# A router on raw tokens in four column tiles behind the attention, and statistics behind each addition

## The diff under test

Layer 0's feed-forward: the statistics of layer 1's queries are made tile by tile behind each addition, and no longer in one pass. Layer 1's attention branch: six pairs of raw tokens are turned after the last weighted sum, two more after the last output projection, through four PSUM banks; the router runs on them with its weights (scaled once at the start of the kernel) as the stationary operand, 32 columns wide, one column tile for each 512 tokens; the scores are copied, turned back and corrected for mean and scale on VectorE. The normalised rows and the residual are made on ScalarE, and stored in the order rows, then output. The two normalisations become one set of small operations. The experts' weights are loaded in three transfers, one at the last query block's start and two after the last weighted sum. The table of each tile's expert is made after the slots are known, and the weight table after the first up product.

```diff
-        wdT = region(E * DC * 2 * HID, E * 4 * D).rearrange("p (e r n) -> p e r n", e=E, r=4)
+        wdT = region(Q0, E * 4 * D).rearrange("p (e r n) -> p e r n", e=E, r=4)
...
+                if l:
+                    sp.wait_ge(sem("scores_done1"), (QB - 1) * UNITS)
+                    load_down(0)
+                    sp.wait_ge(sem("heads_done1"), QB * HG * KT)
+                    load_up()
+                    load_down(1)
...
-            sp.wait_ge(sem("tile_added1"), T + 1)
-            sp.dma_start(wuT, a["w_up"]).then_inc(sem("experts_loaded"), 16)
-            sp.dma_start(wdT, a["w_down"]).then_inc(sem("experts_loaded"), 16)
...
-            sp.wait_ge(sem("rows_made"), 1)
+            sp.wait_ge(sem("rows_made"), T)
+            sp.dma_start(rows(x_dram), xr).then_inc(sem("rows_stored"), 16)
+            sp.wait_ge(sem("rows_made"), 2 * T)
             sp.dma_start(rows(out[0:S]), x_res[:, :, :]).then_inc(sem("out_stored"), 16)
             sp.dma_start(out[S:S + P], x_res[:, 0, :]).then_inc(sem("out_stored"), 16)
-            sp.wait_ge(sem("rows_made"), 2)
-            sp.dma_start(rows(x_dram), xr).then_inc(sem("rows_stored"), 16)
...
+            def turn_raw(n):
+
+                pe.wait_ge(sem("tile_added1"), 2 * n + 3)
+                if n >= 4:
+                    pe.wait_ge(sem("tokens_copied"), 3 * T // 2 + n - 1)
+                for c in range(DC):
+                    for k in range(2):
+                        last = tr(ps[:, n % 4, (2 * c + k) * P:(2 * c + k + 1) * P], x_res[:, 2 * n + k, P * c:P * c + P], ident[:, :])
+                last.then_inc(sem("tokens_turned"), 1)
+
+            def router():
+
+                for c in range(DC):
+                    last = mm(ps[:, 4, 0:E], const("ones"), wr_scaled[:, c, 0:E], start=c == 0, stop=c == DC - 1)
+                last.then_inc(sem("routed"), 1)
+                pe.wait_ge(sem("tokens_copied"), 2 * T + 2)
+                for c in range(DC):
+                    for g in range(QB):
+                        last = mm(ps[32 * g:32 * g + 32, 5, :], wr_scaled[:, c, :], xnT[:, c, QW * g:QW * g + QW], start=c == 0, stop=c == DC - 1)
+                last.then_inc(sem("routed"), 1)
+                pe.wait_ge(sem("tokens_copied"), 2 * T + 3)
+                for k in range(TB):
+                    last = tr(ps[:, 0, P * k:P * k + P], logits[:, P * k:P * k + P], ident[:, :])
+                last.then_inc(sem("routed"), 1)
...
                 weighted(steps - 1)
+                if l:
+                    for n in range((T - TB) // 2):
+                        turn_raw(n)
                 for n in range(S // P - TB, S // P):
                     out_projection(n)
+                if l:
+                    for n in range((T - TB) // 2, T // 2):
+                        turn_raw(n)
+                    router()
...
             def moe():
-                turn_tokens("f1")
-                pe.wait_ge(sem("tokens_copied"), 4 * T // 2 + 2)
-                for t in range(T):
-                    for c in range(DC):
-                        last = mm(ps[:, 5, E * t:E * t + E], xnT[:, c, P * t:P * t + P], wrT[:, c, :], start=c == 0, stop=c == DC - 1)
-                last.then_inc(sem("routed"), 1)
...
+                    if isinstance(j, int) and j == 0:
+                        weight_table()
+                        pe.wait_ge(sem("down_loaded"), 32)
...
             def moe():
-                root("f1")
-                root("rms")
-                turn_tokens("f1")
+                for n in range(T // 2):
+                    act.wait_ge(sem("tokens_turned"), 3 * T // 2 + n + 3)
+                    nc.scalar.copy(xnT[:, :, 2 * P * n:2 * P * n + 2 * P], ps[:, n % 4, :].rearrange("p (c n) -> p c n", c=DC)).then_inc(sem("tokens_copied"), 1)
+                    if n == 5:
+                        nc.scalar.activation(ln_std[:, 0:1], const("ones")[:, 0:1], ACT.Sqrt).then_inc(sem("squared"), 1)
+                act.wait_ge(sem("var_done"), NORM["f1"] + 1)
+                nc.scalar.activation(var2[:, :, :], var2[:, :, :], ACT.Sqrt).then_inc(sem("std_done"), 1)
+
+                act.wait_ge(sem("routed"), 2)
+                nc.scalar.copy(logits, ps[:, 5, :]).then_inc(sem("tokens_copied"), 1)
+                act.wait_ge(sem("var_done"), NORM["f1"] + 2)
+
+                def normal(i, to, t):
+                    nc.scalar.activation(to[:, t, :], x_res[:, t, :], ACT.Identity, scale=rstd2[:, i, t:t + 1],
+                                         bias=shift2[:, i, t:t + 1]).then_inc(sem("rows_made"), 1)
+
+                for t in range(T // 2 + 2):
+                    normal(1, xr, t)
                 act.wait_ge(sem("top2_found"), 1)
                 nc.scalar.activation(top1[:, 3, :], top1[:, 2, :], ACT.Exp).then_inc(sem("top2_exp"), 1)
+                for t in range(T // 2 + 2, T):
+                    normal(1, xr, t)
+                act.wait_ge(sem("rows_made"), T)
+                for t in range(T):
+                    normal(0, x_res, t)
...
-                if tag not in ("a0", "f0", "f1"):
+                if tag not in ("a0", "f0", "a1", "f1"):
                     statistics(src)
...
                     v.tensor_tensor(x_res[:, t, :], x_res[:, t, :], ps[:, t % 4, 0:D], ALU.add).then_inc(sem("ffn0_done"), 1)
+                    dve.wait_ge(sem("ffn0_done"), t + 5)
+                    v.bn_stats(ln_st[:, t, :], x_res[:, t, :]).then_inc(sem("stats_done"), 1)
...
             def moe():
-                moments(x_res, LN_EPS, "f1")
-                normalise_all("f1", xr)
-                moments(xr, RMS_EPS, "rms", raw=True)
-                stage_tokens("f1", lambda dst, i: v.tensor_scalar(dst, token(xr, i), ln_rstd[:, ds(i, 1)], None, ALU.mult))
-                dve.wait_ge(sem("staged"), 4 * T)
-                v.tensor_tensor(x_res[:, :, :], x_res[:, :, :], xr, ALU.add).then_inc(sem("rows_made"), 1)
-                v.tensor_tensor(xr, xr, ln_rstd[:, :].unsqueeze(2).to_broadcast([P, T, D]), ALU.mult).then_inc(sem("rows_made"), 1)
-                route()
+                dve.wait_ge(sem("stats_done"), (NORM["f1"] + 1) * T)
...
+                route(rstd2[:, 1, :])
```

More of the change, by code:

```diff
@@ L153, in decoder @@
         ends = sb("ends", [P, 2, T])
+        var2 = sb("var2", [P, 2, T])
+        rstd2 = sb("rstd2", [P, 2, T])
+        shift2 = sb("shift2", [P, 2, T])
+        wr_scaled = sb("wr_scaled", [P, DC, 32])
         neg_max = sb("neg_max", [P, 1])
@@ L281, in codes @@
             return t.bitcast(kind).rearrange("p (n two) -> p n two", two=2)[:, :, 0]
+        logits = stage[:, :, :, :].rearrange("p a b d -> p (a b d)")[:, 0:QW]
         def bank(b, n):
@@ L393, in look_through_mask, with load_up, load_down @@
                                      ).then_inc(sem("piece_loaded"), 16)
+            def load_up():
+                sp.dma_start(wuT, a["w_up"]).then_inc(sem("up_loaded"), 16)
+            def load_down(half):
+                e = slice(E // 2 * half, E // 2 * half + E // 2)
+                sp.dma_start(wdT[:, e, :, :], a["w_down"][:, e]).then_inc(sem("down_loaded"), 16)
             def fast_attention(l):
@@ L414, in attention @@
                         look_through_mask(qb)
+                else:
+                    sp.wait_ge(sem("tile_added1"), T + 1)
+                    load_down(0)
+                    load_up()
+                    load_down(1)
             for n in range(QB):
@@ L778, in attention @@
                         last.then_inc(sem(f"tile_done{l}"), 1)
+                if l:
+                    pe.wait_ge(sem("tile_added1"), T + 1)
+                    for n in range(T // 2):
+                        turn_raw(n)
+                    router()
             def spread_max(tag, n):
@@ L836, in moe @@
                 last.then_inc(sem("slots_summed"), 1)
-                pe.wait_ge(sem("experts_loaded"), 32)
-                pe.wait_ge(sem("placed"), 1)
+                pe.wait_ge(sem("up_loaded"), 16)
                 pe.wait_ge(sem("slots_known"), 1)
@@ L902, in moe @@
                 turn_slots(0, 1)
-                weight_table()
+                pe.wait_ge(sem("placed"), 1)
                 four(0)
@@ L913, in _ @@
             pe.wait_ge(sem("wk0_loaded"), 16)
-            pe.wait_ge(sem("sums_made"), 2 + 2 * DC)
+            pe.wait_ge(sem("sums_made"), 3 + 3 * DC)
             for n in range(QB):
@@ L954, in _ @@
                     attention(l)
-                pe.wait_ge(sem(f"tile_added{l}"), T + 1)
                 if l == 0:
+                    pe.wait_ge(sem("tile_added0"), T + 1)
                     ffn0()
@@ L1044, in turn_tokens @@
                         src = ps[:, 6 + b, :].rearrange("p (c n) -> p c n", c=DC)
[L1045 to L1049, removed]
+                        nc.scalar.copy(xnT[:, :, ds(n * 2 * P, 2 * P)], src).then_inc(sem("tokens_copied"), 1)
             def fast_attention(l):
@@ L1183, in _ @@
                     attention(l)
```

(50 more changed lines are left out.)

## The computation

```python
x = x + _L0_ffn_ref(_layernorm(x), ...)              # ends in o @ w_down.T
x = x + _L1_xattn_ref(_layernorm(x), ctx, ctx, mask, ...)
x = x + _L1_ffn_ref(_layernorm(x), ...)

def _L1_ffn_ref(x, norm_scale, w_router, w_up, w_down):
    xn = rms_norm(x, norm_scale)                     # EPS = 1e-6; _layernorm has eps 1e-5
    scores = xn @ w_router.T                         # 2048 x 8
    scores_topk, idx = jax.lax.top_k(scores, 2)
    weights = jax.nn.softmax(scores_topk, axis=-1)
    up = moe_linear(xn of each pair, ids, w_up)      # ids = idx.reshape(-1)
    u, gate = jnp.split(up, 2, axis=-1)
    down = moe_linear(u * silu(gate), ids, w_down)
    return sum over the 2 of down * weights + x      # x here is the layer norm's output
```

## Baseline

| what | before |
|---|---|
| median of 3 launches | 1520.0 us (1519.51 to 1521.44) |
| the profiled launch: its own time, span in the trace | 1517.97 us, 1516.0 us |
| PE, ACT, DVE busy (share of the span) | 1299.2 (86%), 1006.9 (66%), 633.4 us (42%) |
| granted TensorE clock, mean | 0.92 of full |
| L1447, first normalisation, 16 DVE instructions | 5.3 us |
| L1291, statistics of 16 tiles in `moe()` | 5.3 us |
| L1625, second normalisation by tiles | 4.8 us |
| L1587, comparison with slot numbers, 4 | 4.6 us |
| `w_up` (8.4 MB) and `w_down` (4.2 MB), issued together: landing | 23.1 and 32.9 us after issue, 12.6 MB / 32.9 us = 0.38 MB/us |
| `x_rows` (2.1 MB), `out` (2.1 MB): landing | 11.0 and 7.8 us after issue |

### One profiled run, no edit

The page is one execution under the profiler, slowest core; times in us unless marked ns, Lnnn a source line. Parts: engine busy times, 40 slices in busy tenths (PEclk is TensorE's granted clock), DMA queues, the critical chain, the costliest instruction groups (busy, mean ns, idle before and its releaser), DMA issues.

```text
span 1516.0 us, 29397 instructions
## 1 busy us (share of the span) xinstructions
PE 1299.2 (86%) x12342; PEld 586.9 (39%) x12343; DVE 633.4 (42%) x939; ACT 1006.9 (66%) x1245; POOL 155.0 (10%) x135
## 2 busy tenths in 40 slices
PE   7759999999999599624768999999999555999996
PEld 4423333333333244313632333333333143666664
DVE  4454554344443554577662231323323475222221
ACT  4549999999999133672057999999999321222221
POOL 1040000000000000110031000000000001444442
PEclk9879999999999699756988999999999757999998
DMA  7663232131211000103033010010000280222222
GB/s 272 226 239 102 76 93 75 56 110 45 67 47 32 1 1 1 45 0 129 11 133 126 2 45 2 2 45 2 2 2 2 111 338 18 42 48 42 48 42 32
DMA packets 45667, 102.71 MB, mean 68 GB/s; under 512 B 3705, under 2 KB 27897, under 8 KB 44346
## 3 DMA queue, kind: packets, MB, share of 16 engines
q1 hardware_dynamic: 37608, 89.60, 16.9%
q0 software_dynamic: 7648, 10.55, 4.2%
q10 hardware_dynamic: 290, 0.79, 0.1%
HBM read 66.58 MB, written 34.66 MB: 67 GB/s over the span
## 4 chain that ended last, share of the span: by engine, by line
PE 81%; DVE 8%; ACT 5%; DMA 2%; issue 2%; POOL 1%; DVEq 0%; POOLq 0%; SPq 0%; ACTq 0%
PE ps L691 26%; PE ps L704 23%; PE ps L863 9%; PE ps L799 6%; PE ps L880 4%; PE ps L817 3%; PE ps L718 2%; PE ps L577 2%; DMA arena<-stack_q 1%; PE ps L872 1%; PE ps L620 1%; DVE arena L1498 1%; PE ps L646 1%; PE ps L825 1%; DVE ln_st L1291 1%
## 5 line engine op out<-in xcount | busy, mean ns | idle before, releaser
L1057 ACT ACTIVATE streams<-ps 128x1024 f32<-128x1024 f32 x832 | 765.6, 1262 | 9.3 <-PE ps L691 8.5
L691 PE MATMUL ps<-arena 99*32 99x512 bf16 x6656 | 465.6, 383 | 14.3 <-DMA arena<-stack_q 14.1
L704 PE MATMUL ps<-streams,arena 128*32 128x512 f32 x3328 | 430.8, 593 | 1.0 <-ACT streams L1057 1.0
L691 PEld LDWEIGHTS ps<-arena 99*32 99x32 bf16 x6656 | 153.2, 96 | 420.8 <-ACT streams L1057 222.0
L863 PE MATMUL ps<-arena,streams 128*128 x312 | 140.5, 593 | 1.7 <-ACT streams L1127 1.7
L1352 DVE COPY streams<-ps 128x512 f32<-128x512 f32 x32 | 22.1, 692 | 276.5 <-PE ps L704 276.5
L704 PEld LDWEIGHTS ps<-streams,arena 128*32 128x32 f32 x3328 | 101.1, 111 | 88.1 <-ACT streams L1057 2.8
L1355 DVE RECIPROCAL streams<-streams 128x512 f32<-128x512 f32 x32 | 107.3, 3353 | 1.1
L1635 DVE TENSOR_TENSOR streams<-ps,streams 128x512 f32<-128x512 f32 x39 | 27.0, 692 | 174.5 <-ACT streams L1143 174.5
L1143 ACT ACTIVATE streams<-ps 128x512 f32<-128x512 f32 x39 | 23.3, 597 | 114.0 <-PE ps L863 114.0
L799 PE MATMUL ps<-streams 128*128 128x512 f32 x192 | 85.8, 608 | 3.0 <-ACT streams L1076 3.0
(11 more groups left out here) (238 smaller groups left out, 1148.4 us busy)
## 6 DMA issues: line engine op xcount, KB each, us to landing
arena<-stack_q SPq DMA_DIRECT2D x8, 1584.0 KB
arena<-stack_k SPq DMA_DIRECT2D x8, 1287.0 KB
stage<-in_mask_Bx1xSxS_if SPq DMA_DIRECT2D x16, 400.5 KB, 3.2
stage<-in_mask_Bx1xSxS_if SPq DMA_DIRECT2D x16, 400.0 KB, 3.1
stack_q<-w_ffn SPq DMA_DIRECT2D x8, 768.0 KB, 3.9
stack_q<-w_ffn SPq DMA_DIRECT2D x8, 512.0 KB, 4.7
arena<-in_w_down SPq DMA_DIRECT2D x1, 4096.0 KB, 32.9
stack_k<-w_ffn SPq DMA_DIRECT2D x4, 624.0 KB, 3.2
```

The source lines that it names most:

```text
L691: last = mm(ps[32 * c:32 * c + 32, 2 * b + i, :], k_stack[0:STACK + NPART, blk, h, at:at + 32], q_ring[0:STACK + NPART, qb % 2, h, :], sta ...
L704: last = mm(ps[32 * i:32 * i + 32, 6 + g % 2, :], v_aug[:, k, g // 2 * 4 + i, g % 2 * DK:g % 2 * DK + 32], ring[:, (2 * t + i // 2) % RING ...
L1057: nc.scalar.activation(ring[:, n % RING, :], ps[:, 2 * (n % 3):2 * (n % 3) + 2, :].rearrange("p b n -> p (b n)"), ACT.Exp, scale=DK ** -0. ...
```

## A guess before measuring

No engine is full; one serial chain from layer 1's last weighted sum to the first expert tile bounds the kernel. 4.9 + 34.0 + 1.2 - 0.5 - 0.4 = 39.2 us gained, so 1481 us, range 1475 to 1487.

## On the chip

The edit saved 2.7% of the run time.

| | before | after |
|---|---|---|
| median | 1519.76 us (1519.3 to 1521.44, 4 launches) | 1478.4 us (1478.26 to 1479.21, 4 launches) |
| span in the trace | 1516.0 us | 1476.4 us |
| mean granted TensorE clock | 0.92 | 0.934 |
| PE, ACT, DVE busy | 1299.2, 1006.9, 633.4 us | 1285.9, 1022.2, 611.0 us |

The ratio is 0.9727 with a 95% interval of 0.971 to 0.9744: 41.4 us less by the medians, 39.6 us by the spans. The two differ because the profiled launch of the kernel before took 1517.97 us, 1.8 us under its median.

The account below looks back on a forecast made before the run.

Parts of the forecast that it names:

- the forecast of 34.0 us: Layer 1's router: the first pick of an expert moves from 1241.1 to 1207.1 us, a gain of 34.0 us.
- the new path from the projections' end to the first pick: Router: from 1200.5 us, last addition, pair turned, copied, column-tiled products, copy, turned back, VectorE operations, releases; first pick at 1207.1.
- The step that failed: Before layer 1's last out projections: six turned pairs at 1.13 us fill PE's wait, overrunning by 0.4; end about 1200.5 us.
- the forecast's row of before: Layer 1's last out projections in the kernel before: 5.4 us at the low clock, ending at 1201.3 us.
- the forecast's own way to end slower: Rows stored behind the weights hold back gather and experts by over 40 us, about 1525 us; chance of slower 0.02.
- Layer 1's statistics: Layer 1's queries: the 5.3 us pass moves behind the additions, only the last statistic of 0.4 us stays; gain 4.9 us.
- The second step that failed: Routing after the picks: ends 1.2 us sooner because the expert table is made after the slots are known.
- The start of the experts: From the slots' rows to the second up product: 12.6 us becomes about 13.1, token copies losing their cover; minus 0.5.
- The setup cost of 0.4 us: Setup of the kernel: adds perhaps 0.4 us.

## Looking back

### Why the prediction was right

The forecast was 1481 us with 1475 to 1487; the measured time is 1478.4 us. By the stretches of the chain the kernel gained 39.6 us where the forecast's sum had 39.2; the other 2 us of the distance come from comparing medians, since the profiled launch of the kernel before was 1.8 us under its median. What bounded the kernel was read rightly. Several smaller steps were not; that their misses cancelled to within 1 us is luck.

**The main cause: one serial chain before the experts was cut from 39.0 to 5.9 us.** Between the end of layer 1's output projections and the first pick of an expert, one stage followed another: the moments with a table load of ScalarE of 1.28 us, a normalisation (5.3 us) and a pass of statistics (5.3 us) on VectorE, the second moments, turning normalised tokens (9.6 us, the only stage in which several engines worked side by side) and 64 matmuls of 8 columns (11.5 us). Now the last pair is turned, copied, multiplied in column tiles, copied and turned back in about 5 us. Two parts were put back, one at a time. A normalisation and a pass of statistics on VectorE, 10.6 us of work, made the first pick 9.7 us later. The thin matmuls in place of the column tiles (10.23 us against 3.30) made it 6.9 us later. The rest of the gain, half of it, was not put back: the turning behind the normalisation and the small operations rest on the reading of the chain alone.

**Why the forecast of 34.0 us for this, 0.8 us in the projections included, met the 33.9 us measured.** It named two passes of statistics and a normalisation of 5.3 us each, but the chain had only one pass of statistics; this cost nothing, as the gain was taken from the stage's ends. It summed the new path from the projections' end to the first pick to 6.6 us, and it took 5.9: the last addition ran beside the turning of the last but one pair, and turning back took 0.67 us and not 1.1. That made up for the step told next.

**The step that failed: that turning six pairs would fill PE's wait before the last output projections and let them end 0.8 us sooner than 1201.3.** It took a pair at 1.13 us, a row at the low clock. Right after the attention the clock was full, six pairs took 2.84 us and PE stood idle for another 3.7 us. Counted from the end of the last weighted sum, the projections ended where the forecast's row of before had ended, 11.8 us behind it. But that row, 5.38 us, held only 48 of the 64 matmuls. All 64 took 6.19 us before (granted clock 0.58) and 5.35 us now (0.68), so 0.8 us were spared after all, from an end that the forecast had set 0.8 us too early. That the turning spared them is likely and not shown: four variants with the same turning also have 5.35 us, but one has 6.38. What the remaining gap cost is shown. With 34 more turning matmuls in it, whose result nobody reads, the clock stayed at 1.00, the projections took 3.71 us and the kernel 1475.2 us, 3.2 us less, of which 1.6 us lie here. In the changed kernel the clock was 0.95 for the first 1.1 us of the projections and 0.50 for the next 3.1, its levels being 2.4 and 1.2 GHz. The Trainium skill, "TensorE: Matmul & The Clock Gate", section "What's actually happening", says that "the default state is throttled, and activity releases the throttle"; the traces agree for the gap of 3.7 us (0.68 behind it, 1.00 without it), but not for a busy PE as such: 64 thin matmuls kept PE and its weight loads busy for 10.2 us, and the granted clock went from 1.00 to 0.50 within them.

**The weights had to move too, and that was foreseen only as harmless.** The forecast had the rows land by 1225 and the output by 1231 us, just as the gather starts (in times of the kernel before, where the last weighted sum ends 6.6 us later). They landed at 1216.9 and 1224.3 us, the rows 8 us ahead of the gather at 1225.1 us. But it booked no gain for loading the weights earlier. With the shortened chain and the weights loaded only at the last addition, the kernel took 1491.8 us: the rows' store took 26.4 us behind the weights and the gather came 9 us late. So 13 of the 41 us depend on the earlier load. There the forecast's own way to end slower came true, rows held back behind the weights, but with 9 us and not over 40. Its sum was right because it took both changes together. In the kernel before, the load itself cost nothing: the weights had landed by 1236 us and the first up product ran at 1273 us.

**Layer 1's statistics.** The forecast was 4.9 us for moving the pass behind the additions. The stretch became 5.0 us shorter, and putting the pass back made it 5.0 us longer.

**The second step that failed: that the routing would end 1.2 us sooner.** Making the table of experts after the slots did save 1.2 us (2.00 us between the last comparison and the slots' copy became 0.79), but PE's first counting matmul began 1.75 us after the picks instead of 0.14 us. The sum is 0.4 us lost. In the three other variants in which weights were still on the way when the picks were made, the matmul was 0.9, 1.0 and 2.2 us late; in the three in which none were, and in the kernel before, it followed after 0.14 to 0.15 us. So the late part is tied to the traffic of the early load. The likeliest cause, which is argued and not shown: PE's next instructions are fetched through the same DMA engines. The queue of instructions moved packets of about 16 KB (96 packets, 1.57 MB), that of the weights packets of about 66 KB (48 packets, 3.15 MB between 1183 and 1190 us). The Trainium skill, "DMA: Bandwidth & Descriptors", section "Queues, rings and completion order", says that a DMA engine takes turns between its queues packet by packet, which would let an instruction packet stand behind a large one. No run here shows that order.

**The start of the experts** was forecast 0.5 us slower, for token copies that nothing hides any more, and was 0.4 us slower. The copies are there (0.64 us on the chain), but the rest is made up otherwise, so the close match is luck: PE had idled for 5.5 us, so the first up product took 5.75 us (granted clock 0.60 over that stretch) and not the 3.51 us of before, while the weight table, now behind it at the full clock, took 1.73 us and not 3.04, and no copies stand before the second up product.

**What no step covered:** 1.0 us between the query projection and the last weighted sum, of which 0.8 us is one load of the queries (9.60 us, now 8.82). The setup cost of 0.4 us didn't show: layer 0's end came 0.5 us sooner.

### What to carry to other kernels

Where a stage is one serial chain of engines, sum the chain from the rows and ask which pieces need the last result at all: a norm that is a scale and a shift per token can be applied behind the product, and then the tokens can be turned while another engine is the one that works. When such a chain is cut by tens of microseconds, the loads that it used to hide have to start earlier by as much; test that separately. Matmul work placed into a gap of PE may have to fill it to the end before its successor keeps the full clock: here the projections took 5.35 us behind a gap filled in part and 3.71 us behind one filled to the end. And a row of the chain shows the matmuls up to where the chain leaves the engine; look up how many there are in all before taking its time as the stage's.

### What the runs showed of the hardware

- 34 matmuls whose result nobody reads, put into PE's last 3.7 idle us, raised the granted clock over the next 64 matmuls from 0.68 to 1.00 and cut their time from 5.35 to 3.71 us.
- 64 matmuls of 8 columns with fresh 128x128 weights took 0.11 us each at the full clock (25 in 2.77 us) and 0.21 us at half of it (21 in 4.45 us); the clock fell in the middle of them although PE was never idle. In all they took 10.2 and 11.5 us, at granted clocks of 0.70 and 0.61.
- Where weights were still being loaded when the picks were made, PE began its next matmul 0.9 to 2.2 us after its last input (four kernels); where none were, 0.14 to 0.15 us (four kernels).
- A store of 2 MB took 26.4 us behind 12.6 MB of loads issued 13 us earlier, and 8.3 us where most of them had landed.
